# Attention over a graph: ScalarE sums the rows' edges 18 steps ahead of the products instead of 17

**Profile.** How to read it: one execution, slowest core, us unless ns; L and a number is a source line. 1 busy time by engine, 2 the same in 40 slices (tenths; PEclk the granted TensorE clock), 3 DMA queues, 4 the chain that set the end, 5 groups by cost and what they waited for, 6 DMA issues and landing times. The chain is left out here.

```text
span 3249.9 us, 54796 instructions
## 1 busy us (share of the span) xinstructions
PE 3090.5 (95%) x21252; PEld 2681.6 (83%) x21252; DVE 2452.9 (75%) x3391; ACT 2147.6 (66%) x2225; POOL 1637.9 (50%) x758
## 2 busy tenths in 40 slices
PE   0799999999999999999997999999999999999998
PEld 0688888888888888888886888888888888888887
DVE  7999999999999999999994954454445454555444
ACT  5899899998998999999994544444434344344443
POOL 4999999999999999999992000000000000000000
PEclk9999999999999999999999999999999999999999
DMA  6888898988898989998884855555556555555553
GB/s 234 225 226 232 237 236 232 236 238 231 224 231 237 239 233 225 244 235 224 228 232 122 295 197 199 196 194 190 203 197 207 194 199 202 194 190 202 191 196 122
DMA packets 532573, 696.27 MB, mean 214 GB/s; under 512 B 416689, under 2 KB 466289, under 8 KB 466289
## 3 DMA queue, kind: packets, MB, share of 16 engines
q1 hardware_dynamic: 532336, 692.97, 73.0%
HBM read 575.28 MB, written 16.94 MB: 182 GB/s over the span
## 5 line engine op out<-in xcount | busy, mean ns | idle before, releaser
L327 POOL TENSOR_TENSOR logits<-logits,scores 128x2048 f32<-128x2048 f32 x256 | 1178.9, 4606 | 127.0 <-ACT logits L363 127.0
L874 DVE TENSOR_TENSOR edges_lo<-edges,edges_hi 128x1024 fp32r<-128x1024 f32 x512 | 627.9, 1226 | 688.9 <-ACT edges_hi L797 687.8
L797 ACT ACTIVATE edges_hi<-edges 128x1024 fp32r<-128x1024 f32 x512 | 543.0, 1061 | 850.6 <-PE a_acc L980 829.0
L589 PE MATMUL acc<-x_parts,pe_hi 128*128 128x256 f16 x5120 | 852.9, 273 | 0.0
L974 PE MATMUL a_acc<-edges_hi,support 128*128 128x512 f32 x2048 | 800.9, 391 | 18.9 <-DVE support L866 18.9
L980 PE MATMUL a_acc<-edges_hi,support 128*128 128x512 f32 x2048 | 797.7, 390 | 0.0
L977 PE MATMUL a_acc<-edges_lo,support 128*128 128x512 f32 x2048 | 797.7, 390 | 0.0
L589 PE MATMUL acc<-x_parts,pe_lo 128*128 128x256 f16 x2560 | 698.1, 273 | 0.0
L766 POOL MEMSET passed<- 128x1 f16 x240 | 25.1, 105 | 1291.6 <-DMA edges<-in_adj_turned 1291.6
L459 DVE TENSOR_SCALAR absent<-logits 128x2048 f32<-128x2048 f32 x256 | 585.8, 2288 | 0.8 <-issue 0.2
L467 DVE CUSTOM_DVE_ANT_0 logits<-logits,absent 128x2048 f32<-128x2048 f32 x256 | 584.6, 2283 | 0.5 <-issue 0.3
(11 more groups left out here) (80 smaller groups left out, 2373.7 us busy)
## 6 DMA issues: line engine op xcount, KB each, us to landing
logits<-in_adj SPq DMA_DIRECT2D x256, 1024.0 KB, 5.6
edges<-in_adj_turned SPq DMA_DIRECT2D x256, 1024.0 KB, 4.8
y_rows<-y SPq DMA_DIRECT2D x64, 130.0 KB, 3.1
y_in<-y_rows SPq DMA_DIRECT2D x16, 520.0 KB, 4.2
x_again<-y_rows SPq DMA_DIRECT2D x16, 520.0 KB, 5.8
logits<-in_x SPq DMA_DIRECT2D x4, 2048.0 KB, 17.1
y<-in_x SPq DMA_DIRECT2D x64, 128.0 KB, 2.6
out<-y SPq DMA_DIRECT2D x16, 512.0 KB, 3.0
```

Source lines behind the costliest of these rows:

```text
L327: pool.tensor_tensor(chunk(o + 1, k, 2), chunk(o, k, 2), scores[:, k * GROUP:(k + 2) * GROUP], ALU.mult).then_inc(scaled, 1)
L589: mm = pe.matmul(acc[off % 2][:, 0:D], weights[:, tile], x_parts[:, j, part, :], start=(j == 0 and weights is hi and part == 0), stop=(j = ...
L797: act.activation(high[:, k % RING, :], edges[:, c % PLACES, k % 2 * GROUP:(k % 2 + 1) * GROUP], ACT.Copy).then_inc(hi_ready, 1)
L874: dve.tensor_tensor(low[:, k % RING, :], edges[:, k // 2 % PLACES, k % 2 * GROUP:(k % 2 + 1) * GROUP], high[:, k % RING, :].bitcast(F32), ...
```

**Old kernel.**

| | before |
|---|---|
| median of the timed runs | 3251.84 us |
| the profiled execution, time | 3251.71 us |
| its span | 3249.9 us |
| PE busy | 3090.5 us (95%) |
| DVE busy | 2452.9 us (75%) |
| ACT busy | 2147.6 us (66%) |
| POOL busy | 1637.9 us (50%) |
| granted TensorE clock | 0.996 of full speed |

**Task.**

```python
# layer 1
scores = jnp.squeeze(x @ H_v, -1)
mask = adj != 0.0
logits = jnp.where(mask, adj * scores[None, :], neg)
m = jnp.max(logits, axis=1, keepdims=True)
e = jnp.where(mask, jnp.exp(logits - m), 0.0)
s = jnp.sum(e, axis=1, keepdims=True)
x = _layernorm(x + (e / jnp.where(s > 0, s, 1.0)) @ x)
# layer 2
A_hat = adj + jnp.eye(8192)
d = jnp.sum(A_hat, axis=1) ** (-0.5)
out = jax.nn.relu((d[:, None] * A_hat * d[None, :]) @ (x @ W.T))
x = _layernorm(x + out)
```

**Change tried.** One constant changes: ScalarE's `sum_adj` leads the products by 18 steps, not 17. `sum_adj` runs where `(k + SUM_AHEAD) % 8` is even, so it moves from the odd steps to the even ones, where `exponentiate` also runs, behind `high_from_psum` and ahead of `exponentiate`. No instruction, size or wait is added or taken away.

```diff
     UNROLL = 6
-    LOAD_AHEAD, SUM_AHEAD, SCALE_AHEAD, MASK_AHEAD = 20, 17, 16, 15
+    LOAD_AHEAD, SUM_AHEAD, SCALE_AHEAD, MASK_AHEAD = 20, 18, 16, 15
     EXP_AHEAD, HIGH_AHEAD, LOW_AHEAD, DMA_AHEAD, PE_AHEAD, PSUM_LOW_AHEAD = 6, 6, 5, 4, 3, 3
     BY_PE, BY_DMA = [0, 2, 4, 6, 7], [1, 3, 5]
```

**Outcome.** Slower: a run takes 3.8% more time than it did.

The kernel took 3373.35 us (median of 4 runs, 3372.49 to 3376.27) against 3251.88 us: 1.0375 of the time before, 95% interval 1.0358 to 1.0393. The profiled execution took 3372.97 us, its span is 3371.2 us.

A forecast was written before the change was run, and what follows sets the result against it. The prediction took VectorE to set the pace of layer 1's 26.04 us block, with the 1.90 us sum now on its loop: 63 x 1.90 = 120 us, and 3251.8 + 120 = 3372 us, 8 times in 10 between 3352 and 3392.

The forecast's parts named there:

- VectorE's wait for that part: Layer 1, step 5 of each block: VectorE's wait for ScalarE's high part was to grow from 0.17 to about 2.1 us.
- a late load: Layer 1 sums need their load two steps earlier; a late one was to add a few tenths of a microsecond a block.
- TensorE might set the block's length and absorb the delay: Layer 1 blocks: GpSimd and TensorE run ahead in VectorE's longer wait, giving 3252 us; chance of within 0.2% was 0.06.
- 63 blocks x 1.90 us = 120 us: Layer 1: about 63 full blocks each lengthen by the whole 1.90 us sum, 120 us in all.
- VectorE has no slack to give back: Layer 1, behind VectorE's wait at step 5: no slack to recover any of the 1.90 us a block.
- doesn't wait for GpSimd: Layer 1: GpSimd's waits for the sum vanish, but VectorE doesn't wait for GpSimd; no size given.

**Why the prediction was right, and where its terms were off.**

**What costs.** The change moved one 1.90 us sum in each block from a gap of ScalarE onto the loop that sets the block's length. A block is 128 rows in 8 steps; where a piece is turned by TensorE, ScalarE takes its high part and then VectorE its low part. The sum used to run ahead of the high part of step 4, where ScalarE has to wait for TensorE's turn anyway; now it runs behind it, and the high part of step 5 comes later. VectorE's wait for that part went from 0.17 to 2.07 us in the regular block (the most frequent length) and from 9.4 to 112.4 us between 200 and 1600 us. The prediction said this, with about 2.1 us, and it is shown from both sides. With the sums of the same pairs as in the changed kernel but this one ahead of the high part again, and its load issued early enough, the kernel took 3249.4 us. With all sums of the old pairs and only this one put behind the high part, it took 3418.2 us: 1.90 us of each block again stand at step 5, and most of the rest is VectorE's wait for GpSimd, which there got this sum late.

**The rivals.** The prediction gave a late load a few tenths of a microsecond a block. With that load issued earlier and nothing else changed, the kernel took 3370.1 us instead of 3373.4, which is 0.05 us a block and hardly clear of the noise; the load was late, by 0.18 to 1.12 us, in five of 60 blocks. That TensorE might set the block's length and absorb the delay was the strongest way to no loss; the block grew by 1.73 us, and TensorE's wait for the low parts grew from 25.8 to 92.2 us between 200 and 1600 us.

**The size.** 63 blocks x 1.90 us = 120 us were predicted, and 121.5 us measured. That close a match is in part luck, as the terms were off and made up for each other:
- The regular block grew by 1.73 us, not 1.90. The prediction said that VectorE has no slack to give back and doesn't wait for GpSimd. That was wrong by 0.17 us: before, at step 1 GpSimd ended its scaling at 1022.75 (1018.18 + 4.57) and VectorE's mask began only at 1022.92, where it began directly behind the low part in the changed kernel. Between 200 and 1600 us the table of waits had only 0.3 us of it, one time: VectorE's instructions overlap by about 0.1 us in the trace, so a gap this short nearly vanishes, and only the distance between starts (1.31 against 1.14 us) shows it. GpSimd's scaling and VectorE's low part and mask before, then the low part and mask of the kernel after:

```profile
1018.18 4.57 POOL L327 TENSOR_TENSOR logits<-logits,scores 128x2048 f32<-128x2048 f32 x1
...
1021.61 1.21 DVE L486 TENSOR_TENSOR pe_lo<-turned,pe_hi 128x1024 f16<-128x1024 f32 x1
...
1022.92 2.29 DVE L467 CUSTOM_DVE_ANT_0 logits<-logits,absent 128x2048 f32<-128x2048 f32 x1
```

```profile
1038.51 1.21 DVE L486 TENSOR_TENSOR pe_lo<-turned,pe_hi 128x1024 f16<-128x1024 f32 x1
1039.65 2.28 DVE L467 CUSTOM_DVE_ANT_0 logits<-logits,absent 128x2048 f32<-128x2048 f32 x1
```

26.03 - 0.17 + 1.90 = 27.76 us, the block that was measured. The kernel with the new lead, the old order and the early load has the old wait of 0.17 us for ScalarE and none for GpSimd, and its block is 25.88 us.
- 60 intervals between blocks count, not 63 (the last three belong to the run-out, which grew by 0.4 us in all); at 1.73 us they are 103.8 us. The missing part came from two things that the prediction's sum didn't have, a later start and irregular blocks.
- The first results come 7.7 us later. In the changed kernel a sum that waits for its load stands ahead of the first exponential, which begins at 94.77 us and not at 87.63. That is not all of it: with the exponential put ahead of the sum it began at 92.53 us, and the first results were still 7.4 us late. The rest of the cause stays open.
- The irregular blocks give 9.8 us. There are 18 of them, 10.6 us above 27.76 in all, where the kernel before had 0.8 us of such. In nine (6.1 us) the granted clock had fallen near half when TensorE, after 2.20 to 2.46 us without work, turned the piece of step 4, the turn took 1.17 to 1.94 us instead of 1.06, and VectorE waited 0.20 to 0.97 us more. In five others (3.8 us) the sum of step 4 had waited for its load; the cause of the last four (0.8 us) stays open. In ten more blocks the clock fell as low, but behind that turn, and they were no longer than the rest.

**What to carry to other kernels.**

A constant that says how many steps ahead a stage runs sets two things, what data it works on and where it stands in its engine's order. Write out the order of the engine over one whole period before and after; most of it may be the same, and one place, where a step has an instruction more than its neighbours, can carry all of the cost. An engine's idle time is worth something only at the place where it stands: work that filled a wait for another engine was free, and the same work just behind that wait is paid in full if the bounding engine waits for what follows. To have an input consumed earlier, check first when its load is issued: the old order with the new lead took 3551 us without the earlier load and 3249 us with it.

**What was not expected of the hardware.**

- In the changed kernel TensorE waited mostly 2.2 to 2.4 us once in each block, and its granted clock fell to about half for a short stretch in 19 of 60 blocks (0.94 over 28 us in 16 of 50 windows). It cost time only in the nine blocks where the fall came before the turn that VectorE waits for. With a wait of 1.80 us in each block, as with the exponential ahead of the sum, the clock was 1.00 in all 50 windows. Which of the waits of 2.2 us lower the clock and which don't, these runs don't tell, and the length of the wait was not varied by itself.
- Order alone between two independent instructions of ScalarE was worth 0.2 us at each place: a dependent instruction right behind its producer on the same engine starts about 0.2 us later than one with other work in between.
- The waits of the profile leave out gaps of about 0.2 us. VectorE's block of 26.03 us held at least four: 0.17 us at step 5 (listed), 0.17 us for GpSimd, 0.19 us at step 7 and 0.18 us at step 4 (these unlisted, found by the distance between starts). At step 4 the low part began at 1005.52, 2.39 us behind the mask before it, where 2.21 us is the distance without a wait, and ScalarE's high part had ended at 1005.48; this gap hangs on TensorE's turn.
